# A convolution with attention over its taps on one core: outputs as tiles of 64 rows, the scores in the middle of a step, and the next conv in one block

## The chip, the cores and the metric

One Trainium2 chip, one of its cores. The metric is device time in microseconds (us), the median of several runs. "Step", "row pair" and "image" are units of this kernel and are explained below.

## What is computed

For each of 8 images (256 channels, 64 x 64): normalise in 32 groups of channels, then a 3 x 3 convolution whose patches are weighted, per position, channel and tap, by 1 + tanh of a sum of two small branches; the image is added to the result.

```
xn  = group_norm(x)                                     # 32 groups of 8 channels
yc  = relu(w_c1 @ xn + b_c1);      c = w_c2 @ yc + b_c2       # 256 -> 64 -> 256, per position
yd  = relu(conv3x3(xn, w_d1)+b_d1); d = w_d2 @ yd + b_d2      # 256 -> 64 -> 9 taps, per position
out[o] = x[o] + sum over channel n, tap k of  W[o,n,k] * patch(xn)[n,k] * (1 + tanh(d[k] + c[n]))
```

## The kernel before

An image is cut into four row pairs (q = 0 to 3) of 16 image rows: even and odd rows are two blocks (b = 0, 1) of 512 positions. A block has nine steps, one for each tap (k = 0 to 8), so a row pair has 18 steps (e = 0 to 17) and an image 72. 256 channels are two halves of 128 partitions (h for the inputs, m for the outputs).

A step g passes through these places:
- **TensorE scores** (L785): two matmuls with 64 rows of weights each, `dsel` by `dpart`, which add the difference of two taps' d to what stands in PSUM (`sc`). One half of the array writes bank h = 0, the other h = 1. At k = 0 two f32 matmuls (L781, two passes each) first write c. Scores of step g wait until tanh of g - 1 has read `sc`.
- **ACT tanh** (L397), two activations from `sc` to `t`. It waits for the scores and for gate of the step before.
- **VectorE gate** (L646): u = (t + 1) * xn shifted by the tap. It waits for both tanh.
- **ACT high** (L404): uh, the f16 part of u; **VectorE low** (L654): ul = u - uh. Both have four buffers. VectorE's order is gate(g), low(g - 1), extra work; ACT's tanh(g), high(g - 1), extra work.
- **TensorE outputs** (L805): wh by uh, wh by ul, wl by uh for two h and two m, 12 matmuls of 128 rows by 128 columns and 512 positions, into two banks `acc`. It waits for low of the step (`lo_done`).

TensorE's order at step g is: scores of step g + 4 (LEAD = 4), some block of the next row pair, outputs of step g. After nine steps VectorE **drains** `acc` (L666) into `osb`, two instructions of 512 columns; the first waits for `summed` (all of m = 0 added), the second for `used` (the step is done), and TensorE's first outputs of the next block wait for `drained`. The drains stand after step 3 (of the block before) and step 12.

The blocks for the next row pair are written out by hand into steps: on TensorE the conv (L826, 72 matmuls of 128 rows by 64 columns, in pairs that write different partitions) half at e = 0 and half at e = 5, `row_sums` (L836, f32, two passes) at 8, `channel_slots` (L845, 12 matmuls) at 9, `tap_products` (L854, f32) at 10, and in q = 1 the group mean (L861) at 12 and variance (L866) at 14 of the next image. On ACT: `x_high` (L414) at 3 and 5, `rows_high` (L408) at 7, 9, 11, 16, `keep_m12` (L418) at 10, `hidden_d` (L422) at 12, `hidden_c` (L427, L430, three activations) at 13, `tap_bias` (L436) at 14. On VectorE: `normalise` (L601) at 2, `x_low` (L614) at 5 and 7, `split_taps` (two instructions each, L624 to L634; the last writes `dpart`) at 14 and 15, and in q = 1 two `stats` (L557) at each of steps 5 to 12. POOL makes the conv's row windows (L291, L296), each gated by `lo_done` of a step. SyncE loads `osb` with the image's rows, stores it after `drained`, and loads the next image after `xn_done`.

Of the kernel before, what the change touches and what calls it, by code (L numbers as in the profile page):

```python
# [34 lines left out]
ALU = mybir.AluOpType  # L35
# [3 lines left out]
P = 128  # L39
TAPS = 9  # L40

ORDER = (4, 0, 1, 2, 3, 5, 6, 7, 8)
# [18 lines left out]
ROW_SUMS_AT, CHANNEL_AT, TAP_PRODUCTS_AT = 8, 9, 10  # L61
MEAN_AT, VAR_AT = 12, 14
# [4 lines left out]
def build(nc, x, w_d1, w_c1, w_out, w_c2, w_d2, vecs, delta, group_avg, row_mix, out):  # L67
    B, C, R, COLS = x.shape
    H = C // P
# [18 lines left out]
    with ExitStack() as ctx:  # L88
# [6 lines left out]
        def sem(name):  # L95
            return ctx.enter_context(nc.semaphore(name))
# [128 lines left out]
        lo_done = sem("lo_done")  # L225
        used = sem("used")
# [154 lines left out]
        def _(act):  # L381
# [73 lines left out]
            def step(i, l, last):  # L455
                q, e = divmod(l, STEPS)
                g, p = IMG * i + l, PAIRS * i + q
                tanh(g, l)
                if not (isinstance(g, int) and g == 0):
                    high(g - 1, (l - 1) % IMG)  # L460
                if isinstance(p, int) and p == 0 and e == 1:
                    rows_high(1, 1, 3)
                if not (last and q >= PAIRS - 2):
                    if e in ROWS_HIGH_AT:
                        rows_high(p + 2, (q + 2) % PAIRS, ROWS_HIGH_AT.index(e))
                if e in X_HIGH_AT and not (last and q == PAIRS - 1):
                    x_high(p + 1, (q + 1) % PAIRS, X_HIGH_AT.index(e))
                if e == M12_AT and not (last and q == PAIRS - 1):
                    keep_m12(p + 1)
                if e == HIDDEN_D_AT and not (last and q == PAIRS - 1):  # L470
                    hidden_d(p + 1)
                if e == HIDDEN_C_AT and not (last and q == PAIRS - 1):
                    hidden_c(p + 1)
                if e == TAP_BIAS_AT and not (last and q == PAIRS - 1):
                    tap_bias(p + 1)
# [14 lines left out]
        def _(dve):  # L490
# [126 lines left out]
            def split_taps(p, q):  # L617

                dve.wait_ge(dsb_done, p + 1)
                nc.vector.tensor_copy(dhi[:, 0], dsb[:]).then_inc(dstep, 1)  # L624
                dve.wait_ge(dstep, 3 * p + 1)
                nc.vector.scalar_tensor_tensor(out=dsb[:], in0=dhi[:, 0], scalar=vec[:, 6:7], in1=dsb[:],
                                               op0=ALU.mult, op1=ALU.add).then_inc(dstep, 1)

            def split_taps_2(p, q):

                dve.wait_ge(dstep, 3 * p + 2)
                nc.vector.tensor_copy(dhi[:, 1], dsb[:]).then_inc(dstep, 1)
                dve.wait_ge(dstep, 3 * p + 3)
                nc.vector.scalar_tensor_tensor(out=dpart[:, q % 2], in0=dhi[:, 1], scalar=vec[:, 7:8], in1=dsb[:],  # L634
                                               op0=ALU.mult, op1=ALU.add).then_inc(dpart_done, 1)
# [21 lines left out]
            def drain(p, b):  # L657
# [49 lines left out]
            split_taps(0, 0)  # L707
            split_taps_2(0, 0)

            def step(i, l, last):  # L710
                q, e = divmod(l, STEPS)
                g, p = IMG * i + l, PAIRS * i + q
                if e == 0:

                    dve.wait_ge(xn_done, p + 1)
                if q == 1 and e == STATS_AT + CHUNKS // 2 and not last:

                    dve.wait_ge(bn_done, i + 2)
                gate(g, l)
                if not (isinstance(g, int) and g == 0):  # L720
                    low(g - 1, (l - 1) % IMG)
                if e == DRAIN_AT and not (isinstance(p, int) and p == 0):
                    drain(p - 1, 1)
                if e == TAPS + DRAIN_AT:
                    drain(p, 0)
                if e == NORMALISE_AT:
                    if q < 2:
                        normalise(i, p + 2, q + 2)
                    elif not last:
                        normalise(i + 1, p + 2, q - 2)  # L730
                if e == SPLIT_TAPS_AT and not (last and q == PAIRS - 1):
                    split_taps(p + 1, q + 1)
                if e == SPLIT_TAPS_AT + 1 and not (last and q == PAIRS - 1):
                    split_taps_2(p + 1, q + 1)
                if e in X_LOW_AT and not (last and q == PAIRS - 1):
                    x_low(p + 1, (q + 1) % PAIRS, X_LOW_AT.index(e))
                if not last:

                    if q == 1 and STATS_AT <= e < STATS_AT + CHUNKS // 2:
                        stats(i + 1, 2 * (e - STATS_AT))  # L740
                        stats(i + 1, 2 * (e - STATS_AT) + 1)
                    if q == 1 and e == STATS_AT + CHUNKS // 2:
                        chan_stats(i + 1)
                    if q == 1 and e == DEV_AT:
                        group_dev(i + 1)
                    if q == 2 and e == 0:
                        group_eps(i + 1)
                    if q == 2 and e == 1:
                        group_root(i + 1)
# [11 lines left out]
            drain(PAIRS * B - 1, 1)  # L761
# [3 lines left out]
        def _(pe):  # L765
# [22 lines left out]
            def outputs(g, l, n):  # L788

                q, e = divmod(l, STEPS)  # L790
                b, k = divmod(e, TAPS)
                tap = ORDER[k]

                rows = slice(1 if q == 0 and b == 0 and tap // 3 == 0 else 0,
                             BR - 1 if q == PAIRS - 1 and b == 1 and tap // 3 == 2 else BR)
                pe.wait_ge(lo_done, g + 1 + LO0)
                for m in range(H):
                    if k == 0:

                        pe.wait_ge(drained, 2 * (n - 1) + m + 1 + DR0)  # L800
                    cols = slice(m * P, (m + 1) * P)
                    into = acc[:, m, :].rearrange("p (r c) -> p r c", c=COLS)[:, rows]
                    for h in range(H):
                        for j, (w, v) in enumerate(((wh, uh), (wh, ul), (wl, uh))):
                            ins = nc.tensor.matmul(into, w[:, h, tap, cols], v[:, l % 4, rows, h, :],  # L805
                                                   start=(k == 0 and h == 0 and j == 0),
                                                   stop=(k == TAPS - 1 and h == H - 1 and j == 2),
                                                   skip_group_check=True)
                    if k == TAPS - 1 and m == 0:
                        ins.then_inc(summed, 1)  # L810
                ins.then_inc(used, 1)

# [75 lines left out]
            def image(i, last):  # L888
                for q in range(PAIRS):
                    final = last and q == PAIRS - 1  # L890
                    for e in range(STEPS):
# [3 lines left out]
                        if not (last and l + LEAD >= IMG):  # L895
                            scores(g + LEAD, la, p + (1 if e + LEAD >= STEPS else 0))
                        if not final:
# [3 lines left out]
                            if e in CONV_AT:  # L901
                                count = len(slots) // len(CONV_AT)
                                conv_slots(p + 1, (q + 1) % PAIRS, CONV_AT.index(e) * count, count,
                                           i + 1 if q == 2 and not last else None)
                            if e == ROW_SUMS_AT:
                                row_sums(p + 1)
# [3 lines left out]
                            if e == TAP_PRODUCTS_AT:  # L910
                                tap_products(p + 1)
# [5 lines left out]
                        outputs(g, l, 2 * p + e // TAPS)  # L917
# [61 lines left out]
```

## Time and profile before

| | |
|---|---|
| median of 3 runs | 2256.02 us (2255.66 to 2256.06) |
| the profiled execution | 2256.84 us, of which the span of its instructions 2254.8 us |
| busy in the span | TensorE 2172.6 us (96%), VectorE 1806.5 (80%), ACT 1583.8 (70%), POOL 700.6 (31%) |
| mean granted TensorE clock | 0.992 |
| one image in the middle | about 271 us, 67 to 68.6 us a row pair |

Busy shares are means over the span. TensorE's matmuls are pipelined: one of 512 positions is shown as lasting some 380 ns, but they start 216 ns apart, so starts are to be read rather than durations. A tile written as 64*128 has 64 rows and 128 columns of weights.

### The profile page before, as it was taken

Reading aid. Unit: us, or ns where it says so; the run is one execution under the profiler, and the core shown is the slowest. Engines: PE = TensorE matmul, PEld = TensorE weight load, DVE = VectorE, ACT = ScalarE, POOL = GpSimd, SP = SyncE. Lnnn points to the kernel's source line nnn. Section 1 sums busy time; section 2 is a strip of 40 time slices with the busy share of each in tenths; the row PEclk is TensorE's granted clock in tenths of the full one; section 3 lists DMA queues with packets and bytes.
Section 4 is the critical chain, followed back from the end, with each engine's and each line's share of the span. In section 5 each row is a group of like instructions: output and inputs, shape, how many; then the busy total and the mean of one; then the engine's idle time right before and its main releaser. Section 6 shows DMA issues by size and latency. Waiting matters only on the chain.

```text
span 2254.8 us, 34241 instructions
## 1 busy us (share of the span) xinstructions
PE 2172.6 (96%) x11168; PEld 880.8 (39%) x11168; DVE 1806.5 (80%) x1822; ACT 1583.8 (70%) x2117; POOL 700.6 (31%) x513
## 2 busy tenths in 40 slices
PE   2599999999999999999999999999999999999998
PEld 1244444343444444444344444444444443444333
DVE  7679777897778977788877987789777897777776
ACT  1577777777776777776777767777777777776765
POOL 1533333333333333333333333233333233333100
PEclk9699999999999999999999999999999999999999
DMA  3012111201113101131101311102111201111101
GB/s 143 19 37 76 38 38 39 95 19 38 38 39 113 38 2 37 39 112 38 38 5 36 113 38 38 39 25 89 38 38 39 94 20 38 38 38 38 38 10 47
DMA packets 27755, 107.03 MB, mean 47 GB/s; under 512 B 1824, under 2 KB 2464, under 8 KB 27296
## 3 DMA queue, kind: packets, MB, share of 16 engines
q1 hardware_dynamic: 27264, 104.47, 12.7%
q8 instruction: 101, 1.65, 0.3%
q14 instruction: 102, 0.84, 0.1%
q10 hardware_dynamic: 288, 0.07, 0.0%
HBM read 70.98 MB, written 33.55 MB: 46 GB/s over the span
## 4 chain that ended last, share of the span: by engine, by line
PE 94%; DVE 2%; issue 2%; POOL 1%; ACT 1%; DVEq 0%; ACTq 0%; POOLq 0%
PE acc L805 66%; PE yp L826 11%; PE sc L785 8%; PE sc L781 3%; PE yp L845 2%; PE yp L854 2%; PE yp L836 1%; ACT t L397 0%; DVE bnst L557 0%; DVE u L646 0%; POOL xt L291 0%; POOL xn L313 0%; DVE ul L654 0%; DVE wpart L510 0%; DVE xt L291 0%
## 5 line engine op out<-in xcount | busy, mean ns | idle before, releaser
L397 ACT ACTIVATE t<-sc,vec 128x512 f32<-128x512 f32 x1152 | 713.1, 658 | 598.7 <-PE sc L785 497.1
L646 DVE SCALAR_TENSOR_TENSOR u<-t,xn 128x1024 f32<-128x1024 f32 x576 | 701.9, 1219 | 406.6 <-ACT t L397 404.4
L805 PE MATMUL acc<-uh,wh 128*128 128x512 f16 (+1 forms) x2304 | 873.2, 379 | 3.1 <-DVE osb L666 3.1
L805 PE MATMUL acc<-ul,wh 128*128 128x512 f16 (+1 forms) x2304 | 868.1, 377 | 0.0
L805 PE MATMUL acc<-uh,wl 128*128 128x512 f16 (+1 forms) x2304 | 868.1, 377 | 0.0
L654 DVE TENSOR_TENSOR ul<-u,uh 128x1024 f16<-128x1024 f32 x576 | 710.0, 1233 | 0.1
L291 POOL TENSOR_TENSOR xt<-xn 128x528 f32<-128x528 f32 x248 | 383.4, 1547 | 791.8 <-DVE ul L654 527.0
L404 ACT ACTIVATE uh<-u 128x1024 f16<-128x1024 f32 x576 | 609.1, 1058 | 0.5 <-PE acc L805 0.5
L296 POOL TENSOR_TENSOR xtl<-xt,xth 128x528 f16<-128x528 f32 x248 | 302.0, 1218 | 568.8 <-DVE ul L654 563.4
L805 PEld LDWEIGHTS acc<-uh,wh 128*128 128x128 f16 x2304 | 225.4, 98 | 358.4 <-issue 122.7
L805 PEld LDWEIGHTS acc<-uh,wl 128*128 128x128 f16 x2304 | 225.4, 98 | 267.0
L805 PEld LDWEIGHTS acc<-ul,wh 128*128 128x128 f16 x2304 | 225.7, 98 | 221.0 <-issue 20.5
L785 PE MATMUL sc<-dpart,dsel 64*128 64x512 bf16 x1152 | 227.6, 387 | 11.5 <-ACT t L397 8.2
L826 PE MATMUL yp<-xth,wdh 128*64 128x512 f16 x768 | 153.0, 394 | 10.0 <-DVE xtl L296 10.0
L408 ACT ACTIVATE xth<-xt 128x1056 f16<-128x1056 f32 x128 | 138.4, 1081 | 28.1 <-DVE xt L291 19.5
L785 PEld LDWEIGHTS sc<-dpart,dsel 64*128 64x128 bf16 x1152 | 56.6, 93 | 242.9 <-issue 221.0
L826 PE MATMUL yp<-xtl,wdh 128*64 128x512 f16 x768 | 151.1, 390 | 0.0
L826 PE MATMUL yp<-xth,wdl 128*64 128x512 f16 x768 | 151.1, 389 | 0.0
L666 DVE SCALAR_TENSOR_TENSOR osb<-acc,wdescale,osb 128x512 f32<-128x512 f32 x128 | 89.7, 740 | 6.3 <-PE acc L805 6.3
L781 PE MATMUL sc<-yc,wc 64*128 64x512 f32 x256 | 75.5, 649 | 6.1 <-DVE dpart L634 6.1
L557 DVE BATCH_NORM_STATS2 bnst<-xraw 128x6 f32<-128x512 f32 x128 | 81.2, 679 | 0.0
L614 DVE TENSOR_TENSOR xcl<-xn,xch 128x1024 f16<-128x1024 f32 x64 | 77.8, 1217 | 0.0
(73 smaller groups left out, 825.5 us busy)
## 6 DMA issues: line engine op xcount, KB each, us to landing
xraw<-in_x_dram SPq DMA_DIRECT2D x32, 1024.0 KB, 8.9
osb<-in_x_dram SPq DMA_DIRECT2D x32, 1024.0 KB, 5.2
out_dram<-osb SPq DMA_DIRECT2D x32, 1024.0 KB, 4.0
wstage<-in_w_out_dram SPq DMA_DIRECT2D x1, 1280.0 KB, 13.9
osb<-in_w_out_dram SPq DMA_DIRECT2D x1, 1024.0 KB, 15.3
uh<-in_w_d_dram SPq DMA_DIRECT2D x1, 576.0 KB, 3.7
dsel<-in_delta_dram SPq DMA_DIRECT2D x1, 576.0 KB, 11.9
gavg<-in_group_avg_dram ACTq DMA_DIRECT2D x1, 64.0 KB, 3.5
```

The lines of the kernel that those rows point to most:

```text
L291: return eng.tensor_tensor(xt[:, c % XT_SLOTS, part], flat(rows_of(q, first))[:, part], flat(rows_of(q, second))[:, part], op)
L296: return eng.tensor_tensor(flat(xtl[:, q % 2, w])[:, part], xt[:, c % XT_SLOTS, part], flat(xth[:, q % 2, w])[:, part], ALU.subtract)
L397: nc.scalar.activation(t[:, :, h, :], sc[:, h, :].rearrange("p (r c) -> p r c", c=COLS), ACT.Tanh, bias=vec[:, 2 + h:3 + h]).then_inc(t_do ...
L404: nc.scalar.activation(flat(uh[:, l % 4]), u[:, l % 2], ACT.Copy).then_inc(hi_done, 1)
L408: nc.scalar.activation(flat(xth[:, q % 2, WINDOWS[c]]), xt[:, c % XT_SLOTS], ACT.Copy).then_inc(xth_done, 1)
L646: nc.vector.scalar_tensor_tensor(out=u[:, l % 2].rearrange("p (r c) -> p r c", c=COLS), in0=t[:].rearrange("p r h c -> p (r h) c"), scalar ...
L654: nc.vector.tensor_tensor(flat(ul[:, l % 4]), u[:, l % 2], flat(uh[:, l % 4]), ALU.subtract).then_inc(lo_done, 1)
L666: nc.vector.scalar_tensor_tensor(out=rows, in0=acc[:, m, :].rearrange("p (r c) -> p r c", c=COLS), scalar=wdescale[:, 2:3], in1=rows, op0= ...
L781: nc.tensor.matmul(sc[:, h, :], wc2[rows, :], yc[rows, (b + h) % 2, :], start=True, stop=False, skip_group_check=True)
L785: nc.tensor.matmul(sc[:, h, :], dsel[rows, b, k, :], dpart[rows, q % 2, :], start=False, stop=True, skip_group_check=True).then_inc(s_done, 1)
L805: ins = nc.tensor.matmul(into, w[:, h, tap, cols], v[:, l % 4, rows, h, :], start=(k == 0 and h == 0 and j == 0), stop=(k == TAPS - 1 and ...
L826: ins = nc.tensor.matmul(yp[M * half:M * half + M, 0 if pair[0] == 0 else 1, :], (wdh, wdh, wdl)[j][:, c, h, k, :], (xth, xtl, xth)[j][:, ...
```

## The change

- `outputs` is called twice a step (turn 0 and 1). Each call has 12 matmuls of 64 rows: the lower half of the partitions adds into one bank, the upper half into the other, and in turn 1 the banks are swapped. Turn 1 waits for a new semaphore `turned`, which turn 0's last matmul sets. Which half starts with which bank alternates with k. `outputs_last` keeps the form of before for the last four steps of all.
- The scores of step g + 4 stand between the two turns, and `row_sums` after them at e = 2.
- The conv of the next row pair is one block of 72 matmuls at e = 0; `tap_products` and then `channel_slots` are at 9; the variance at 16.
- ACT: both `x_high` at 3, `rows_high` at 6, 8, 10, 15, `keep_m12` at 4, `hidden_d` at 7, `tap_bias` and then `hidden_c` at 12.
- VectorE: drains at 2 and 11, both instructions waiting for `used`; `normalise` at 2, in q = 0 also at 3 and in q = 1 none; both `x_low` at 3; the four instructions of `split_taps` one each at 12 to 15; `stats` by a table; `chan_stats` at 11, `group_eps` and `group_root` at 1 and 2 of q = 2.

```
-DRAIN_AT = 3
-NORMALISE_AT = 2
-STATS_AT, DEV_AT = 5, 16
-X_HIGH_AT, X_LOW_AT = (3, 5), (5, 7)
-ROWS_HIGH_AT = (7, 9, 11, 16)
+DRAIN_AT = 2
+NORMALISE_AT, NORMALISE_LAST_AT = 2, 3
+STATS = {0: 1, 1: 1, 2: 3, 3: 4, 4: 1, 5: 1, 6: 1, 7: 1, 8: 1, 9: 1, 10: 1}
+CHAN_AT, DEV_AT, EPS_AT, ROOT_AT = 11, 16, 1, 2
+X_HIGH_AT, X_LOW_AT = 3, 3
+ROWS_HIGH_AT = (6, 8, 10, 15)
-M12_AT, HIDDEN_D_AT, HIDDEN_C_AT, TAP_BIAS_AT = 10, 12, 13, 14
-SPLIT_TAPS_AT = 14
-CONV_AT = (0, 5)
-ROW_SUMS_AT, CHANNEL_AT, TAP_PRODUCTS_AT = 8, 9, 10
-MEAN_AT, VAR_AT = 12, 14
+M12_AT, HIDDEN_D_AT, TAP_BIAS_AT, HIDDEN_C_AT = 4, 7, 12, 12
+SPLIT_TAPS_AT = 12
+ROW_SUMS_AT, TAP_PRODUCTS_AT, CHANNEL_AT = 2, 9, 9
+MEAN_AT, VAR_AT = 12, 16
...
                 for m in range(H):
-                    if m == 0:
-                        dve.wait_ge(summed, 2 * p + b + 1)
+                    if last and m == 0:
+                        dve.wait_ge(summed, 1)
                     else:
                         dve.wait_ge(used, TAPS * (2 * p + b + 1) + USED0)
...
+            def outputs(g, l, n, turn):
+                k, rows = l % TAPS, output_rows(l)
+                if turn == 0:
+                    pe.wait_ge(lo_done, g + 1 + LO0)
+                else:
+                    pe.wait_ge(turned, g + 1)
+                for h in range(H):
+                    for j, (w, v) in enumerate(((wh, uh), (wh, ul), (wl, uh))):
+                        for half in range(2):
+                            m = (k + turn + half) % 2
+                            part = slice(M * half, M * half + M)
+                            first = k == 0 and turn == 0 and h == 0 and j == 0
+                            if first:
+                                pe.wait_ge(drained, 2 * (n - 1) + m + 1 + DR0)
+                            ins = nc.tensor.matmul(
+                                acc[:, m, :].rearrange("p (r c) -> p r c", c=COLS)[:, rows],
+                                w[part, h, ORDER[k], m * P:(m + 1) * P], v[part, l % 4, rows, h, :],
+                                start=first, stop=False, skip_group_check=True)
+                ins.then_inc(used if turn == 1 else turned, 1)
...
+                        outputs(g, l, n, 0)
+                        scores(g + LEAD, la, p + (1 if e + LEAD >= STEPS else 0))
+                        if not final:
+                            if e == ROW_SUMS_AT:
+                                row_sums(p + 1)
+                        outputs(g, l, n, 1)
```

## Rows read from the trace of the kernel before

**Rows 1.** The page: the span, busy time by engine, the chain of waits by line.
```profile
span 2254.8 us, 34241 instructions
...
PE 2172.6 (96%) x11168; PEld 880.8 (39%) x11168; DVE 1806.5 (80%) x1822; ACT 1583.8 (70%) x2117; POOL 700.6 (31%) x513
...
PE acc L805 66%; PE yp L826 11%; PE sc L785 8%; PE sc L781 3%; PE yp L845 2%; PE yp L854 2%; PE yp L836 1%; ACT t L397 0%; DVE bnst L557 0%; DVE u L646 0%; POOL xt L291 0%; POOL xn L313 0%; DVE ul L654 0%; DVE wpart L510 0%; DVE xt L291 0%
```
**Rows 2.** Busy time by stretch: conv block to conv block, around q = 1.
```profile
1246.56:1315.13 68.57, 68.57 (x354) 27.96 (x353) 64.07 (x78) 49.29 (x67) 22.50 (x17) 1.00 0.26 93
```
**Rows 3.** The chain in order of time in one row pair: start, us, what.
```profile
1335.38 4.14 PE yp L826 x36
...
1348.57 1.05 PE yp L836 x2
...
1352.54 1.42 PE yp L845 x12
...
1363.64 0.32 PE sc L785 x2
1363.96 2.70 PE acc L805 x12
...
1369.67 1.06 PE sc L781 x4
```
**Rows 4.** Timeline around one scores pair: start, us, instruction.
```profile
1002.39 0.38 PE L805 MATMUL acc<-uh,wl 128*128 128x512 f16 x1
...
1002.71 0.39 PE L785 MATMUL sc<-dpart,dsel 64*128 64x512 bf16 x2
...
1003.03 0.39 PE L805 MATMUL acc<-uh,wh 128*128 128x512 f16 x1
...
1003.21 1.24 ACT L397 ACTIVATE t<-sc,vec 128x512 f32<-128x512 f32 x2 [2.12 <-PE sc L785]
```
**Rows 5.** Timeline of TensorE within a conv block.
```profile
996.11 0.38 PE L826 MATMUL yp<-xtl,wdh 128*64 128x512 f16 x2
996.33 0.38 PE L826 MATMUL yp<-xth,wdl 128*64 128x512 f16 x2
```
**Rows 6.** Weight loads by line and form: busy us, mean ns.
```profile
L805 PEld LDWEIGHTS acc<-ul,wh 128*128 128x128 f16 x2304 | 225.7, 98 | 221.0 <-issue 20.5
...
L785 PEld LDWEIGHTS sc<-dpart,dsel 64*128 64x128 bf16 x1152 | 56.6, 93 | 242.9 <-issue 221.0
```
**Rows 7.** Timeline: a drain (two instructions) and the weight load that waited for the first.
```profile
743.25 1.40 DVE L666 SCALAR_TENSOR_TENSOR osb<-acc,wdescale,osb 128x512 f32<-128x512 f32 x2
...
744.04 0.10 PEld L805 LDWEIGHTS acc<-uh,wh 128*128 128x128 f16 x1 [0.42 <-DVE osb L666]
```
**Rows 8.** Timelines of ACT: a turn with rows_high, and steps 13 of a row pair.
```profile
1193.29 1.24 ACT L397 ACTIVATE t<-sc,vec 128x512 f32<-128x512 f32 x2 [0.68 <-DVE u L646]
...
1196.36 1.24 ACT L397 ACTIVATE t<-sc,vec 128x512 f32<-128x512 f32 x2
...
1352.65 1.24 ACT L397 ACTIVATE t<-sc,vec 128x512 f32<-128x512 f32 x2 [1.04 <-PE sc L785]
...
1354.75 0.78 ACT L427 ACTIVATE yc<-yp,vec,wdescale 128x512 f32<-128x512 f32 x1
1355.54 1.56 ACT L430 ACTIVATE yc<-yp,vec,wdescale 64x512 f32<-64x512 f32 x2
```
**Rows 9.** Timelines of VectorE: gates, and the last part of split_taps.
```profile
1192.04 1.22 DVE L646 SCALAR_TENSOR_TENSOR u<-t,xn 128x1024 f32<-128x1024 f32 x1
...
1353.92 1.23 DVE L646 SCALAR_TENSOR_TENSOR u<-t,xn 128x1024 f32<-128x1024 f32 x1 [0.24 <-ACT t L397]
1355.06 1.22 DVE L654 TENSOR_TENSOR ul<-u,uh 128x1024 f16<-128x1024 f32 x1
...
1365.32 1.56 DVE L634 SCALAR_TENSOR_TENSOR dpart<-dhi,vec,dsb 128x512 bf16<-128x512 bf16 x1
1366.81 1.21 DVE L646 SCALAR_TENSOR_TENSOR u<-t,xn 128x1024 f32<-128x1024 f32 x1
```

More of the change, by code:

```diff
@@ L225, in build @@
         lo_done = sem("lo_done")
+        turned = sem("turned")
         used = sem("used")
@@ L463, in step @@
                 if not (last and q >= PAIRS - 2):
[L464 to L475, printed above, removed]
+                    for c in range(WIN):
+                        if e == ROWS_HIGH_AT[c]:
+                            rows_high(p + 2, (q + 2) % PAIRS, c)
+                if not (last and q == PAIRS - 1):
+                    if e == X_HIGH_AT:
+                        x_high(p + 1, (q + 1) % PAIRS, 0)
+                        x_high(p + 1, (q + 1) % PAIRS, 1)
+                    if e == M12_AT:
+                        keep_m12(p + 1)
+                    if e == HIDDEN_D_AT:
+                        hidden_d(p + 1)
+                    if e == TAP_BIAS_AT:
+                        tap_bias(p + 1)
+                    if e == HIDDEN_C_AT:
+                        hidden_c(p + 1)
             for l in range(ROLL):
@@ L706, in _ @@
             weights_low(2)
-            split_taps(0, 0)
-            split_taps_2(0, 0)
+            for part in range(4):
+                split_taps(0, 0, part)
             def step(i, l, last):
@@ L715, in step @@
                     dve.wait_ge(xn_done, p + 1)
-                if q == 1 and e == STATS_AT + CHUNKS // 2 and not last:
+                if q == 1 and e == CHAN_AT and not last:
                     dve.wait_ge(bn_done, i + 2)
@@ L725, in step @@
                     drain(p, 0)
[L726 to L749, printed above, removed]
+                if q == 0 and e == NORMALISE_AT:
+                    normalise(i, p + 2, 2)
+                if q >= 2 and e == NORMALISE_AT and not last:
+                    normalise(i + 1, p + 2, q - 2)
+                if e == X_LOW_AT and not (last and q == PAIRS - 1):
+                    x_low(p + 1, (q + 1) % PAIRS, 0)
+                    x_low(p + 1, (q + 1) % PAIRS, 1)
+                if q == 0 and e == NORMALISE_LAST_AT:
+                    normalise(i, p + 3, 3)
+                if SPLIT_TAPS_AT <= e < SPLIT_TAPS_AT + 4 and not (last and q == PAIRS - 1):
+                    split_taps(p + 1, q + 1, e - SPLIT_TAPS_AT)
+                if q == 1 and e in STATS and not last:
+                    done = sum(n for c, n in STATS.items() if c < e)
+                    for c in range(done, done + STATS[e]):
+                        stats(i + 1, c)
             for l in range(ROLL):
@@ L894, in image @@
                         la = (l + LEAD) % IMG
-                        if not (last and l + LEAD >= IMG):
-                            scores(g + LEAD, la, p + (1 if e + LEAD >= STEPS else 0))
+                        n = 2 * p + e // TAPS
                         if not final:
@@ L900, in image @@
                                 pe.wait_ge(dsb_done, p + 1)
[L901 to L906, printed above, removed]
+                                conv_slots(p + 1, (q + 1) % PAIRS, 0, len(slots), i + 1 if q == 2 and not last else None)
+                            if e == TAP_PRODUCTS_AT:
+                                tap_products(p + 1)
                             if e == CHANNEL_AT:
```

70 lines of the change are left out of this document (40 added, 30 removed).

## The prediction

> **What bounds the kernel now.** I read the page first [rows 1]: TensorE is busy 96% of a 2254.8 us span and holds 94% of the chain of waits, mostly the output matmuls of L805; read that as "TensorE sets the end", not as "TensorE runs at its peak". The split by row pair says the same: even in the stretch with the statistics, where VectorE is busiest, it has 64.07 us of work against 68.57 [rows 2]. So the question is where TensorE loses time, and the chain in order of time gives it [rows 3]. A plain step is 0.32 us of scores and 2.70 us of outputs, 3.02 us for 13 slots of 512 columns. One slot is 0.216 us ((2.70 - 0.32) / 11), so 13 need 2.81. The rest is at the borders: from the last output (tile 128*128) to the scores (64*128) is 0.32 us, from the scores pair back again 0.32 [rows 4], each some 0.10 longer than a slot. Two changes of tile shape per step cost 0.20 us, over 576 steps 116 us. The granted clock is 1.00 in that stretch [rows 2], the upper level (2.4 GHz), so none of it is clock.
>
> **The change, part by part.**
>
> *Outputs as 64-row tiles.* Twelve matmuls become 24, which run as 12 pairs, each half of the array feeding its own accumulator. The trace has no run of such f16 pairs. From below: the scores are one such pair, to two banks, and take one slot plus a border [rows 4]; the conv's pairs (tiles of 64 columns) start 0.22 us apart, with two loads to the slot [rows 5]. From above: the whole conv is 4.14 us for 18 pairs, 0.230 each with its borders, some 0.226 without. A 64-row load lasts 93 ns against 98 for a full one, and the two of a pair start together [rows 6, 4]. I take 0.216: aligned rows read like today's. Both ends stay for the range.
>
> *The scores amid the step* now sit between two half steps of the same tile shape: both borders go.
>
> *The new wait* (`turned`). The second half writes bank b from the rows that wrote bank a, so it waits for the last pair of the first half. That pair's end is 0.38 us after its start, a wait on another engine let TensorE go some 0.04-0.05 us after the release [rows 7]: 0.44 in all. The scores' slot between them hides 0.43. The load behind the wait then isn't loaded ahead; after today's borders that costs about 0.01 more. I take 0.02 a step; bounds 0 and 0.10 (a border like today's). Queued behind the waiting load are this half's matmuls and the next step's; lo_done is signalled early enough that only TensorE's own time is lost.
>
> A plain step becomes 12 x 0.216 + 0.216 + 0.02 = 2.83, 0.193 less. The last four steps keep the old form: 572 x 0.193 = **110.4 us off**.
>
> *What now stands between 64-row tiles.* row_sums and tap_products are full tiles and took the shape border for nothing; each block is 1.05 us [rows 3]. Moved into the step, row_sums pays two borders of its own, +0.21. Tap products plus channel slots (1.05 + 1.42) have three borders instead of the one that they add now, +0.22. The conv in one block has two borders and two slower first loads where the two blocks added as much: 0. Group mean and variance, 14 in all, get two borders each where now they have none, +0.21 each. The f32 scores at k = 0 (1.06 us [rows 3]) may now have their first weights loaded ahead: -0.05 x 64 (from 0 to -0.10). Sum 31 x 0.43 + 2.9 - 3.2 = **13 us back**. TensorE alone: 2256.8 (the profiled execution) - 110.4 + 13.1 = **2159.5**.
>
> *The loop behind the scores.* Here I expect the second cost. tanh starts 0.50 after scores [rows 4]; gate starts 1.27 after tanh, and the next tanh 1.25 after gate [rows 8, 9], so the loop turns in 2.5 us, under 2.83. gate plus low take 2.26 on VectorE (1.13 each to the next start). But scores(g+4) overwrite what tanh(g+3) reads, and must find it ended, 1.24 plus 0.05 for the semaphore after its start, so there is only about 1 us to lose. At ACT's step 12 the change puts tap_bias and the three hidden_c activations (0.78 + 1.56) together, the latter behind channel_slots. Times from the start of scores 12:
> - Last output pair of step 8 starts at 1.32 (0.24 + 5 x 0.216), has ended at 1.71; tap products start at 1.63 (a border), channel slots at 2.69 (two passes of 0.53), their last pair at 3.81 (1.42 less the border out), ended 4.20. hidden_c runs 4.22 to 6.6 (0.78 + 1.56): tanh 13 starts at 6.59, where 5.9 (scores 13 + 0.50) was to be had.
> - Scores 13 at 5.43 (3.81 + a border + 6 slots), 14 at 8.26, 15 at 11.09, 16 due at 13.92.
> - gate 13 at 7.86 (6.59 + 1.27), low 12, then the second part of split_taps, 1.49 to the next start as the last part's [rows 9]: gate 14 at 11.61, tanh 15 at 12.85, ended with its semaphore 14.14: scores 16 wait **0.22**.
> - gate 15 at 14.32 (11.61 + 2.26 + a cast of 0.45); tanh 16 at 15.91, as rows_high at step 15 makes ACT's turn 3.06 [rows 8]: scores 17 wait **0.23**.
> - gate 16 at 18.07 (the last part of split_taps, 1.49): tanh 17 at 19.31: the next pair's scores 0 wait **0.57**.
> So 1.0 us a row pair, 0.56 where the group mean holds TensorE for 0.45 us anyway. dpart itself is ready at 18.1 (gate 15, low 14, the last part), two before scores 0 need it. Of 31 row pairs with a next one, seven have a group mean: 24 x 1.0 + 7 x 0.56 = **28 us**. What was late stays late by no more than this: step 0's conv lets tanh and gate catch up. This cost is coupled: whatever lengthens TensorE's steps is first taken out of it. Bounds 0 (the taps' late steps find slack that I miss) and 35.
>
> *Work moved on VectorE and ACT.* The drains, at steps 2 and 11 instead of 3 and 12, now both wait for the block's last step, since both banks fill to the end: in the times above released at 1.73, 0.7 each [rows 7], both banks free at 3.2. At step 9 TensorE is in tap products and channel slots until 4.1, at step 0 in the conv's 8.3: hidden. In the last pair there is no such cover, and it waits 1.7 us twice, about as now. Nine of 16 statistics (0.60 each), both x_low (1.13 each), both x_high and the last normalise go to steps 0 to 3, where the 8.3 us conv keeps scores 4 away: VectorE's extras there are 9 us (9 x 0.60 + 2 x 1.13 + 1.3), with four turns of 2.5 it is 19, and scores 0 to scores 4 are 4 x 2.83 + 0.9 + 8.3 = 20.5 apart; seven more at 2.26 + 0.60 = 2.86 a step against 2.83 cost nothing visible. SyncE's store and load hang on drained as before, a step earlier. POOL's windows stay tied to the same steps, and its last one (behind low 16) is some steps ahead of the conv that reads it. 0 us.
>
> *A page's rule against the change.* The trace first: on full tiles each weight load starts with the matmul ahead of it, and a slot is still 0.216, so loads of the rows in use are hidden [rows 4, 6]. The Trainium skill, TensorE: Matmul & The Clock Gate, Part 3 (packing small matmuls), says that a weight load overlaps matmuls in flight only when its row group differs. By it a pair could not hide its loads, which is rival 5 below; this trace, with 0.216 a slot on full tiles, speaks against it.
>
> **Sum.** 2159.5 + 28 = 2187.5 on the profiled execution (2256.8, span 2254.8); the median of the runs is 0.8 lower, so **2187 us**.
>
> **Rivals.**
> 1. *The loop costs nothing* (hidden_c and the taps absorbed): 2159, and 2148 if the wait is hidden too. For it: today's trace shows hardly any such wait; against: today hidden_c and tap_bias stand in different steps. 0.15.
> 2. *A pair takes 0.226, as the conv's do on average.* 6,864 x 0.010 = +69, less the 28 of the loop, which vanish: 2230. For it: the conv; against: its own slots of 0.22. 0.12.
> 3. *The other side: a pair takes over 0.230* (two 128-column loads a slot, twice the weights of the conv's). TensorE alone has 97 us in hand over 6,864 pairs, so from 0.230 on the change is slower: at 0.24, 2159 + 6,864 x 0.024 = 2324. 0.09.
> 4. *VectorE falls behind in the statistics' pair*, or the half step keeps a border (the scores are bf16, the outputs f16), or the wait costs 0.10 a step: 572 x 0.08 = 46, less 28: 2205; to 2220 with both. 0.08.
> 5. *Weight loads of rows in use are exposed*, 93 ns [rows 6] a pair: 6,864 x 0.093 = 638 on 2159, about 2800. Against it: full tiles hide theirs. 0.01.
> Likeliest, 2175 to 2203: 0.55.
>
> **The numbers.** The range takes rivals 1, 2 and 4 in: 2150 to 2232; outside are 3, 5 and the far end of 1, under 2 in 10. A measurement here tells some 0.2% (4.5 us) from nothing. Faster 0.88, within 0.2% 0.02, slower 0.10.
>
> **What would show it.** Output pairs starting 0.216 apart; no border around scores; about 0.45 us from the last pair of the first half to the second half; a plain step of 2.83. Conv as one block of 8.3. Waits of the scores for tanh at steps 12 to 14, about 1 us a row pair. If pairs start 0.226 or more apart, or the scores wait elsewhere, the sum is wrong.

## The result and the profile after

The changed kernel takes 2233.1 us (median of 4 runs, 2225.0 to 2234.2) against 2255.84 (4 runs, 2255.0 to 2256.1): ratio 0.9892, 95% interval 0.9869 to 0.9916. It is 22.7 us faster where 69 were forecast, and 1 us outside the range.

The page of the kernel after (its profiled execution took 2232.5 us):

```profile
span 2230.5 us, 48424 instructions
...
PE 2089.6 (94%) x18032; PEld 884.0 (40%) x18032; DVE 1783.2 (80%) x1822; ACT 1593.8 (71%) x2117; POOL 707.1 (32%) x513
...
q8 instruction: 156, 2.56, 0.5%
q14 instruction: 102, 0.84, 0.1%
...
PE 92%; issue 5%; DVE 2%; ACT 1%; POOL 1%; ACTq 0%; DVEq 0%; POOLq 0%
```

TensorE has 83 us less work than in [rows 1], 2089.6 for 2172.6, but the span is only 24 shorter: 141 us of it are now outside TensorE's work, where there were 82, and 5% of the chain is "issue", time in which an engine waited for nothing that the profile shows. So one part of the change gave what it was to give, and something else took most of it back.

**What came as forecast.** The chain in order of time in an undisturbed row pair (start, us, what), to be read against [rows 3]:

```profile
1339.17 1.32 PE acc L832 x12
1340.49 1.06 PE yp L879 x2
1341.55 1.42 PE yp L870 x12
1342.96 1.40 PE acc L832 x12
1344.37 0.22 PE sc L787 x2
1344.58 2.61 PE acc L832 x24
1347.19 0.22 PE sc L787 x2
...
1358.51 0.86 PE sc L783 x4
```

A plain step is 0.22 + 2.61 = 2.83 us, from one scores pair to the next (3.02 before). TensorE's own timeline around one scores pair, answering to [rows 4]:

```profile
1349.64 0.38 PE L832 MATMUL acc<-uh,wl 64*128 64x512 f16 x2
1349.86 0.38 PE L787 MATMUL sc<-dpart,dsel 64*128 64x512 bf16 x2
1350.09 0.39 PE L832 MATMUL acc<-uh,wh 64*128 64x512 f16 x2
1350.32 0.38 PE L832 MATMUL acc<-ul,wh 64*128 64x512 f16 x2
```

Pairs start 0.215 apart, there is no border before the scores (1349.64 to 1349.86), and the second half starts 0.45 after the last pair of the first (1349.64 to 1350.09): the wait for `turned` is as long as forecast and the scores' slot hides all but 0.01 to 0.02 of it. The row pair from 1304.80 to 1369.37 takes 64.57 us.

**Where the time went.** Busy time by stretch, one image, conv block to conv block (start:end, length; busy of TensorE, its weight loads, VectorE, ACT, POOL; granted clock, DMA share, GB/s), as in [rows 2]:

```profile
1163.67:1239.39 75.72, 66.73 (x566) 28.15 (x568) 52.76 (x52) 47.61 (x66) 22.26 (x17) 0.93 0.23 85
1239.39:1304.80 65.41, 65.41 (x571) 27.62 (x572) 59.44 (x70) 49.56 (x68) 23.60 (x17) 1.00 0.09 34
1304.80:1369.37 64.57, 64.57 (x566) 27.20 (x568) 52.70 (x52) 49.56 (x68) 21.99 (x16) 1.00 0.09 34
1369.37:1435.60 66.23, 63.60 (x564) 27.11 (x564) 54.21 (x52) 51.60 (x70) 21.98 (x16) 1.00 0.09 33
```

Three of the four row pairs are full of TensorE's work or nearly; q = 0 has 9 us without any and a lower clock, q = 3 has 2.6 us without any. In images 1 to 6, q = 0 takes 73.6 to 77.0 us; in image 7, which has no next image to load and lies outside the loop, it takes 63.6. The mean of the six is 75.4, 11.8 more; with the 2.6 to 3.0 of q = 3 that is some 14.5 us an image, six times: 87 us. The chain through that place:

```profile
1160.03 1.16 PE acc L832 x12
1161.19 2.48 issue
1163.67 8.22 PE yp L851 x72
...
1175.84 0.49 ACT m L420
1176.32 4.92 issue
1181.24 0.07 ACTq L484
...
1181.39 4.77 issue
1186.16 0.05 ACT t L399
```

Two things are to be seen. At 1161.19 TensorE stands 2.48 us before the conv: there its own loop over the images ends (L946), and the code behind the branch is not there yet: in each of the six images a packet of instructions starts 1.0 us behind this branch, and the next instruction comes after 3.4 to 3.9. And from 1176.32 ACT stands 4.92, lets a few instructions of its sequencer go, and stands another 4.77 before the next tanh: L484 is ACT's loop, which closes behind step ROLL - 1 = 4. VectorE closes its own in the same place. The branch itself was taken at 1174.24, so ACT's next instruction came 7.0 us behind it (5.7 to 7.0 over the images, VectorE 5.4 to 6.1); in the kernel before the same branches cost ACT 2.95 to 3.3 and VectorE 2.8 to 3.1. What differs is seen in SyncE's queue (start, us, what), first in the kernel after, then in the kernel before, whose ACT branch is at 1180.27:

```profile
1172.41 2.45 SPq L254 DMA_DIRECT2D xraw<-in_x_dram  x4
...
1246.28 2.27 SPq L252 DMA_DIRECT2D xraw<-in_x_dram  x4
```

and in the stretches around (same columns as above):

```profile
1163.60:1178.40 14.80, 14.73 (x136) 6.96 (x136) 10.99 (x12) 3.80 (x6) 4.60 (x3) 1.00 0.72 260
1178.40:1183.30 4.90, 0.07 (x2) 0.00 (x0) 0.00 (x0) 0.00 (x0) 0.23 (x1) 1.00 1.02 400
1183.30:1193.50 10.20, 6.05 (x24) 2.11 (x26) 4.71 (x4) 5.40 (x7) 2.38 (x2) 0.50 0.14 56
```

The next image (four DMAs of 1 MB) is issued 2 us ahead of ACT's branch, and while ACT waits for its code the DMA engines are full, 400 GB/s. The trace's packets show the code waiting too: in the kernel before a packet of instructions starts 0.6 to 0.8 us behind ACT's branch, here the first one 3.1 to 4.0 us behind it, in all six images. TensorE starts nothing from 1178.12 to 1187.45, and its clock falls to the lower level (0.50, 1.2 GHz) for 10.2 us. Over the whole kernel 65 us run at that level between 94 and 2227, where the kernel before has none between 98.6 and 2252. The load waits for the image's last `normalise`, which the change moved from q = 1, step 2 to q = 0, step 3; the page's number of instruction packets in q8 went from 101 (1.65 MB) to 156 (2.56 MB), which fits the longer code of 24 matmuls a step, while q14's stayed at 102.

### The profile page after: what moved, and what is told of

It is laid out like the page before. It is cut to its first block, busy times and chain, and to the rows that moved or that the text cites. A ratio compares the mean times of both kernels' runs of the same rounds, so it can differ in the third digit from the quotient of the medians.

```text
span 2230.5 us, 48424 instructions
## 1 busy us (share of the span) xinstructions
PE 2089.6 (94%) x18032; PEld 884.0 (40%) x18032; DVE 1783.2 (80%) x1822; ACT 1593.8 (71%) x2117; POOL 707.1 (32%) x513
## 3 DMA queue, kind: packets, MB, share of 16 engines
q8 instruction: 156, 2.56, 0.5%
## 4 chain that ended last, share of the span: by engine, by line
PE 92%; issue 5%; DVE 2%; ACT 1%; POOL 1%; ACTq 0%; DVEq 0%; POOLq 0%
PE acc L832 66%; PE yp L851 12%; PE sc L787 6%; PE sc L783 3%; PE yp L870 2%; PE yp L861 2%; PE yp L879 2%; PE acc L806 0%; DVE bnst L562 0%; POOL xt L293 0%; ACT t L399 0%; ACT uh L406 0%; POOL xn L315 0%; DVE wpart L515 0%; DVE xt L293 0%
## 5 line engine op out<-in xcount | busy, mean ns | idle before, releaser
L832 PE MATMUL acc<-uh,wh 64*128 64x512 f16 x4576 | 873.9, 378 | 2.4 <-DVE osb L668 2.4
L832 PE MATMUL acc<-ul,wh 64*128 64x512 f16 x4576 | 867.1, 375 | 0.0
L832 PE MATMUL acc<-uh,wl 64*128 64x512 f16 x4576 | 866.7, 375 | 0.0
L293 POOL TENSOR_TENSOR xt<-xn 128x528 f32<-128x528 f32 x248 | 363.2, 1465 | 838.3 <-DVE ul L656 635.4
L298 POOL TENSOR_TENSOR xtl<-xt,xth 128x528 f16<-128x528 f32 x248 | 328.7, 1326 | 483.0 <-DVE ul L656 477.7
L832 PEld LDWEIGHTS acc<-uh,wh 64*128 64x128 f16 x4576 | 223.0, 94 | 432.7 <-PE acc L832 161.7
L832 PEld LDWEIGHTS acc<-uh,wl 64*128 64x128 f16 x4576 | 223.9, 94 | 268.2 <-issue 3.5
L832 PEld LDWEIGHTS acc<-ul,wh 64*128 64x128 f16 x4576 | 224.6, 95 | 199.8 <-issue 2.8
L619 DVE TENSOR_TENSOR xcl<-xn,xch 128x1024 f16<-128x1024 f32 x64 | 100.7, 1613 | 0.0
L851 PEld LDWEIGHTS yp<-xth,wdh 128*64 128x64 f16 x768 | 44.2, 110 | 80.1 <-issue 42.5
```

The source lines that it names most:

```text
L293: return eng.tensor_tensor(xt[:, c % XT_SLOTS, part], flat(rows_of(q, first))[:, part], flat(rows_of(q, second))[:, part], op)
L298: return eng.tensor_tensor(flat(xtl[:, q % 2, w])[:, part], xt[:, c % XT_SLOTS, part], flat(xth[:, q % 2, w])[:, part], ALU.subtract)
L619: nc.vector.tensor_tensor(centre(xcl, b), inside(q, b), centre(xch, b), ALU.subtract).then_inc(xcl_done, 1)
L832: ins = nc.tensor.matmul(acc[:, m, :].rearrange("p (r c) -> p r c", c=COLS)[:, rows], w[part, h, ORDER[k], m * P:(m + 1) * P], v[part, l % ...
L851: ins = nc.tensor.matmul(yp[M * half:M * half + M, 0 if pair[0] == 0 else 1, :], (wdh, wdh, wdl)[j][:, c, h, k, :], (xth, xtl, xth)[j][:, ...
```

## The experiments

The theory: ACT's and VectorE's loop branches now fetch their code behind the image load, and TensorE's own branch is no longer covered. The rival: the load or the waits for tanh have nothing to do with it and the blocks' new places are at fault. Four kernels run together first (the kernel before took 2253.34 us beside them). Nothing is left out of the computation in any kernel here. A gain or loss against the change is the difference of the two ratios, times 2255.8. Gaps of TensorE are given from one start to the next, with the slot of 0.216 in them; "issue" in a chain is without it.

**The load issued later, the branches as they are.** Edit:

```
-                    sp.wait_ge(xn_done, PAIRS * i + PAIRS)
+                    sp.wait_ge(d_done, PAIRS * i + 2)
```

> The changed kernel, except that SyncE starts the next image's load only after tap_products of step 9 in q = 0, six steps later. Theory A (the code of ACT and VectorE behind their loop branches, at step 5 of q = 0, is fetched behind the 4 MB of the image's load that starts at step 3): ACT goes on 3 us after its branch instead of 6 to 7, nothing is late after it, the q = 0 row pairs fall from 74 to 77 us to about 64, the time from 2233 to about 2160; what TensorE loses at its own branch (2.5 to 3 us an image) stays. Theory B (ACT is late for a reason in the order of the work at steps 4 and 5, such as keep_m12 behind the conv, or the branch itself): the gap at step 5 stays at some 10 us and the time within 5 us of 2233.

2185.86 us, ratio 0.9702 (0.9688 to 0.9715), some 43 us better than the change as it was. ACT at the same branch (start, us, instruction, idle before):

```profile
1156.63 0.60 ACT L420 ACTIVATE m<-yp 128x512 f32<-128x512 f32 x1
1160.47 1.24 ACT L399 ACTIVATE t<-sc,vec 128x512 f32<-128x512 f32 x2 [3.24 <-issue]
```

and the stretch of that wait:

```profile
1157.23:1160.47 3.24, 2.15 (x24) 0.88 (x20) 0.93 (x1) 0.00 (x1) 1.30 (x1) 1.00 0.03 8
```

With the DMA engines at 8 GB/s, the tanh comes after 3.24 us of idle time instead of 9.84; a packet of instructions starts within 0.6 us of the branch, and ACT's next instruction comes 2.9 to 3.2 us behind it, as in the kernel before. The load's part in the delay is thereby shown. The time missed its expectation by 26 us: ACT's undisturbed 3 us were still seen by the scores (gaps of 2.6 to 2.7), as between step 0's conv and step 9 no block now covers them, and TensorE's gap stayed.

**The loops closed elsewhere, the load as it is.** Edit: `ROLL = 5` becomes `ROLL = 12`; ACT and VectorE then close their loops behind step 11.

> The changed kernel with the loops of ACT and VectorE closing at step 12 of q = 0 instead of step 5; the image's load stays where it is. Theory A: the branch now comes some 25 us after the load has started and is not late: as with the later load, about 2160. Theory B (a stall tied to steps 4 and 5): 2233. If the branch itself is what costs, at step 12 instead of 5 it costs as much as before: some 2225 to 2240, with ACT late at step 12.

2166.05 us, 0.9613 (0.96 to 0.9626), some 63 us better, 6 us above the expectation. ACT around its branch at 1164.7:

```profile
1164.62 1.24 ACT L399 ACTIVATE t<-sc,vec 128x512 f32<-128x512 f32 x2
...
1167.41 1.24 ACT L399 ACTIVATE t<-sc,vec 128x512 f32<-128x512 f32 x2 [0.58 <-PE sc L787]
```

The load is still issued at q = 0, step 3 (1141.76), 23 us ahead of the branch, and runs at 340 GB/s without harm, so it is enough here to keep the two apart. ACT's 2.4 to 2.7 us lie where it would have waited for scores in any case; the q = 0 pairs take 63.6 us, one 65.2. TensorE's gap before the conv, 2.8 to 3.4 us, stays.

**TensorE's loop closed behind the conv.** Edit: the conv of q = 0 is called at the loop's end.

```
-                            if e == 0:
+                            if e == 0 and q > 0:
...
             with pe.Fori(0, B - 1) as i:
                 image(i, False)
+                conv_at(PAIRS * i + PAIRS, 0, None)
```

> The changed kernel with TensorE's loop closing just behind the conv block of q = 0, step 0, instead of ahead of it. Theory: the 3.4 to 3.9 us of TensorE's branch show as 2.5 to 3 us of idle time since only a half step is queued ahead of it; behind the conv more matmuls are queued and the idle time goes: 7 x 2.7 = 19 us less, about 2214, the stall of ACT at step 5 as it is. Rival: the queue holds too little either way, or the branch waits for the matmuls ahead of it: within 4 us of 2233.

2219.43 us, 0.9846 (0.9833 to 0.986), some 10 us better; q = 3 pairs are down to 63.6. But the gap did not go, it moved behind the conv and shrank from 2.8 to 3.3 us to 1.9 to 2.8. The chain there:

```profile
1157.92 8.15 PE yp L851 x72
1166.07 1.68 issue
1167.75 1.59 PE acc L832 x12
```

The expectation that the conv's 8 us cover the branch was wrong. My reading: only what is already queued when the branch is reached covers it, and the conv's matmuls come two to a slot, so that the queued ones are done in half the time of as many full tiles. No run isolates that.

**Both: load later and TensorE's loop behind the conv.**

> The changed kernel with the later load and TensorE's loop closing behind the conv. Theory A with the branch theory: no row pair longer than 65.5 us from the second on, clock at its upper level from the warm-up to the end, 7 x 257.2 + 89 + 64 + 65 + 64 + 57 = about 2142. If the two stalls are one and the same: no better than the later load alone.

2178.56 us, 0.9666 (0.9653 to 0.9679), short of the expectation by 36 us: with the load away, gaps of 1.5 to 1.9 and 2.4 to 2.8 us an image remain. Both engines' bare branches still show in places without cover.

**The loops in places with cover.** TensorE's loop closes behind the channel slots of q = 0, step 9 (its code is split into `ahead` and `behind` that point), ACT's and VectorE's behind step 11; the load as in the change. The kernel before took 2255.76 beside this and the next three.

```
-ROLL = 5
+ROLL = 12
...
+            ahead(0, False)
             with pe.Fori(0, B - 1) as i:
-                image(i, False)
-            image(B - 1, True)
+                behind(i, False)
+                ahead(i + 1, False)
+            behind(B - 1, True)
```

> The changed kernel with the loops of ACT and VectorE closing at step 12, and TensorE's behind channel_slots of step 9, where its queue holds the half step, tap_products and channel_slots: 1.3 + 1.06 + 1.55 = 3.9 us of matmuls against 3.4 to 4.0 us for the branch. Theory (the branch is reached as soon as the half step's wait is over, and its code must come while the queue lasts): idle time at the branch 0 to 0.4 us, no stretch at the lower clock after the warm-up, 2166 less 7 x 2.8 less a little: 2142 to 2147. Rival (the queue holds too few instructions of this kind, whatever stands there): 1.5 to 2 us idle as with the loop closing behind the conv, 2155 to 2160.

**2150.88 us**, 0.9533 (0.952 to 0.9546), the fastest kernel of the study, 4 us above the upper expectation. One image by row pairs:

```profile
1123.70:1187.86 64.16, 63.81 (x566) 27.59 (x568) 54.97 (x55) 49.51 (x68) 22.27 (x17) 1.00 0.27 101
...
1317.84:1381.44 63.60, 63.60 (x566) 27.20 (x568) 51.85 (x48) 49.14 (x67) 22.02 (x16) 1.00 0.10 34
```

The row pairs q = 1 and 2 are those of the change to 0.01 us, q = 0 fell from 75.72 to 64.16 and q = 3 from 66.23 to 63.60. TensorE's branch still takes 3.4 to 3.8 us; it is hidden behind the queued slots but for 0.5 to 0.9 us an image, by which the q = 0 pairs (64.1 to 64.5) exceed that of image 7 (63.6). No stretch between 96 and 2147 is at the lower clock.

**The parts of `split_taps` two and two.** On top of the last kernel, parts 0 and 1 at step 13, 2 and 3 at step 15, as before the change they stood in pairs:

```
-                if SPLIT_TAPS_AT <= e < SPLIT_TAPS_AT + 4 and not (last and q == PAIRS - 1):
-                    split_taps(p + 1, q + 1, e - SPLIT_TAPS_AT)
+                if e in (13, 15) and not (last and q == PAIRS - 1):
+                    for part in (0, 1) if e == 13 else (2, 3):
+                        split_taps(p + 1, q + 1, part)
```

> The kernel with the loops closing at steps 9 and 12, and the parts of split_taps in pairs, as before the change: the first two at step 13, the last two at 15. Theory P (a part with two inputs in SBUF lasts 1.55 us where a POOL instruction is already running when it starts, and 0.75 where it starts within 0.03 us of low, ahead of POOL): each follows a cast of 0.45 again and lasts 1.55; by the working of the prediction the scores wait for tanh 0.67, 0.23 and 0.83 us a row pair, some 1.7 us, 40 to 55 us in all. Rival (their length has another reason, the place in the loop is harmless): 0.75 each, and no difference of over 5 us.

2203.35 us, 0.9768 (0.9755 to 0.9782): 52.5 us slower than the kernel above, within the expected 40 to 55. The profile's groups by form of the kernel after (count, busy us and mean ns, idle before):

```profile
L629 DVE SCALAR_TENSOR_TENSOR dsb<-dhi,vec,dsb 128x512 f32<-128x512 bf16 x32 | 24.8, 775 | 0.0
```

and of this one:

```profile
L629 DVE SCALAR_TENSOR_TENSOR dsb<-dhi,vec,dsb 128x512 f32<-128x512 bf16 x32 | 49.2, 1538 | 1.1
```

The same instruction lasts half as long in the change (the last part, which writes `dpart`, 0.774 against 1.531). VectorE in the kernel after:

```profile
1347.81 1.22 DVE L656 TENSOR_TENSOR ul<-u,uh 128x1024 f16<-128x1024 f32 x1
1348.94 0.75 DVE L629 SCALAR_TENSOR_TENSOR dsb<-dhi,vec,dsb 128x512 f32<-128x512 bf16 x1
```

POOL there:

```profile
1349.11 1.64 POOL L298 TENSOR_TENSOR xtl<-xt,xth 128x528 f16<-128x528 f32 x1 [3.52 <-DVE ul L656]
```

VectorE with paired parts:

```profile
1260.43 0.42 DVE L626 CAST dhi<-dsb 128x512 bf16<-128x512 f32 x1
1260.88 1.56 DVE L629 SCALAR_TENSOR_TENSOR dsb<-dhi,vec,dsb 128x512 f32<-128x512 bf16 x1
```

and POOL with them:

```profile
1260.59 1.30 POOL L298 TENSOR_TENSOR xtl<-xt,xth 128x528 f16<-128x528 f32 x1 [3.40 <-DVE ul L656]
```

The low of each step releases POOL. Directly behind low, the part starts before POOL (1348.94 against 1349.11), lasts 0.75, and POOL's operation is stretched to 1.64. Behind the cast it starts when POOL already runs (1260.88 against 1260.59) and lasts 1.56, POOL's staying at 1.30. The two edits differ in the cast ahead as well as in POOL, so a case with the cast and without POOL is needed, and the kernel before has one: its last row pair prepares no windows, POOL is idle, and behind the same cast the part lasts 0.75:

```profile
2171.82 0.42 DVE L624 CAST dhi<-dsb 128x512 bf16<-128x512 f32 x1
2172.27 0.75 DVE L626 SCALAR_TENSOR_TENSOR dsb<-dhi,vec,dsb 128x512 f32<-128x512 bf16 x1
```

It is the same in every case of `before`, `after` and `taps_paired`: 0.74 to 0.75 us with POOL idle or starting later, 1.55 to 1.67 with POOL at work when the part starts. The gate, which has one input in SBUF and one (`t`) in PSUM, takes 1.22 with POOL at work or not.

This also decides on the loop behind the scores: with parts of 1.5 us the row pairs q = 0 to 2 take 65.5, 67.2 and 66.5 us, where the change has 65.4 at q = 1 and 64.6 at q = 2, and the loop costs time as the prediction's mechanism says.

**Only the tiles of 64 rows.** The kernel before with `outputs` in two halves of 64-row tiles, `turned` between them, the scores ahead of both and drains that wait for the whole step; everything else in its old place:

```
-                        outputs(g, l, 2 * p + e // TAPS)
+                        outputs(g, l, 2 * p + e // TAPS, 0)
+                        outputs(g, l, 2 * p + e // TAPS, 1)
```

> The kernel before with only the outputs changed: two half steps of 64-row tiles with the wait between them and nothing else there, the scores ahead of both as before, drains waiting for the whole step. Theory: the border around the scores goes (0.20 us), but from the last pair of a half step to the next half is 0.44 us instead of a slot of 0.216, so a plain step is 3.03 to 3.05 against 3.02; the blocks between pay more borders, 1 us a row pair, and TensorE's branch shows 2 us more an image: 2285 to 2305, slower than before. So the gain is that of the scores' place. Rival (the tiles alone bring the gain, the wait is hidden): about 2.83 a step, 2180.

2316.24 us, 1.0267 (1.0252 to 1.0283): slower. The chain:

```profile
1131.61 0.21 PE sc L782 x2
1131.83 1.31 PE acc L805 x12
1133.14 0.05 issue
1133.19 1.47 PE acc L805 x12
```

A step is 0.22 + 1.31 + 0.05 + 1.47 = 3.05 us, where the change has 2.83: 0.22, one slot, is what the scores between the halves are worth, and without them the new tiles gain nothing over 3.02. The step is as expected; the time is above the expectation by 11 to 31 us. TensorE's branch shows as gaps of 2.9 to 3.3 us ahead of the scores, of which the expectation had 2, and I put the rest down to the blocks, which now have borders that the old tiles shared; no run isolates that.

**The load early in the old kernel.** Three kernels, each with the kernel before as the base: the last `normalise` at q = 0, step 3 (beside the kernels above); a control with `ROLL = 6`; and both edits (these two beside 2255.44).

```
+                if q == 0 and e == 3:
+                    normalise(i, p + 3, 3)
```

> The kernel before with only the last normalise moved from q = 1, step 2 to q = 0, step 3, so that the next image's load starts just ahead of the loop branches of ACT and VectorE at step 5. Theory A: ACT goes on 6 to 7 us after its branch instead of 3.0 to 3.3 in this kernel too; TensorE has the second half of the conv (4.1 us) at step 5 to cover some of it: 1 to 4 us an image late, 2262 to 2285. Rival (the collision needs something of the changed kernel): gap 3 us, 2256.

2255.58 us, 0.9999 (0.999 to 1.0008). That tells nothing for or against: SyncE first waits for the drain's store and issued the load at 1187.4, 8 us after ACT's branch (1179.4), so nothing met.

> The control for the next: the kernel before with the loops of ACT and VectorE closing at step 6 instead of 5. The branch of ACT takes some 3 us as at step 5, but no conv block covers it there: 0.5 to 2 us an image late, 2258 to 2270.

2269.49 us, 1.0059 (1.0042 to 1.0076): moving the branch by one step costs 14 us by itself. It leaves the cover that it had, and it also gets longer: ACT's next instruction comes 4.1 to 5.6 us behind the branch, where the kernel before has 2.95 to 3.3, without an image load in flight. Why, no run shows.

> The kernel before with the loops closing at step 6 and the last normalise at q = 0, step 3, so that the image's load starts in the same microseconds as ACT's branch, ahead of it or just behind. Theory A: ACT goes on 5 to 7 us after its branch instead of 3, and an image takes 2 to 5 us more than with the loops at step 6 alone: 15 to 35 us above that control. Rival (the collision needs something else of the changed kernel): the control's time within 4 us and a gap of 3 us.

2279.0 us, 1.0106 (1.0089 to 1.0123), 9.5 us over its control, where 15 to 35 were expected and at most 4 by the rival. SyncE's queue:

```profile
1197.11 2.54 SPq L252 DMA_DIRECT2D xraw<-in_x_dram  x4
```

The load now comes 0.3 us behind ACT's branch (1196.8) and ahead of VectorE's (1199.0). VectorE's next instruction comes 5.5 to 6.2 us behind its branch, 3.3 to 4.0 in the control; ACT, which asked first, is nearly as in the control (5 to 5.7 against 4.1 to 5.6). So the collision is not a property of the new kernel; that who is late depends on who asks before the load is my reading of these two engines. It is a weak run as to the size.

## Why the prediction was wrong

The forecast was 2187, the time is 2233. By its steps:

- **The tiles of 64 rows, the scores amid, `turned`: right.** 0.215 a pair for 0.216, a hidden wait of 0.01 to 0.02, a step of 2.83; `rows64_only` shows that the tiles alone gain nothing: what they save at the borders goes into the wait, unless the scores hide it. A pair of 0.226 and more (rivals 2, 3 and 5, 0.22 of the chances) did not come about, also where each pair loads two full sets of 128 columns. The conv's average of 0.226, on which rival 2 rested, is a mixture of 0.215 to 0.216 and 0.225 to 0.230, by the column at which a window is read (last section).
- **What stands between the tiles: nearly right.** A step with row sums takes 3.97, 1.14 more than a plain one (0.95 before); one with tap products and channel slots 5.41, 2.58 more (2.36 before in two steps); the conv 8.15 to 8.26. The f32 scores and the step behind them take 6.49, 0.83 more than two plain steps, where they took 6.99, 0.95 more: 0.12 off instead of the 0.05 that I took, 64 times. Row pair q = 2, worked out in this way, is 64.58 and took 64.57. TensorE alone was to be 2158.7 on the median; with the branches covered the kernel takes 2150.9 (0.9533 x 2255.8 = 2150.5). Of the 8 us, 4 to 5 are the f32 scores; what the others are stays open.
- **The loop behind the scores: 28 us forecast, nothing seen.** The mechanism stands: with parts of 1.5 us it costs 52.5 us (`taps_paired`). What failed is the size of a term. I took 1.49 for each of the two long parts from [rows 9], where a cast stood ahead and POOL was at work; spread one to a step behind low they last 0.75, so gate 14 came 2.94 behind gate 13 (1346.67 to 1349.61) instead of 3.75, and the scores of steps 16, 17 and 0 never waited. tanh 13 did start 6.6 us behind scores 12, as worked out. The `x_low` operations went the other way (1.61 on average for 1.22, now that a POOL operation is at work in about half of them); hidden behind the conv.
- **"Work moved on VectorE and ACT: 0 us", and no term for the loops' ends: this failed, and by 82 us.** I wrote that SyncE's store and load hang on `drained` as before. That holds for `osb`; the next image's load hangs on the image's last `normalise`, which I moved on VectorE and counted there (1.3 us) without following its semaphore to the 4 MB which it releases. And I had not looked at the loops' ends at all: no busy time is shown for a branch, and before the change it lay under blocks. From the change as it was (0.9892) closing ACT's and VectorE's loops behind step 11 gives 63 us (0.9613), TensorE's behind step 9 another 18 (0.9533), each ratio taken of 2255.8; from the median 2233.1 to 2150.5 it is 82.6. The load's own share in the 63, taken from the other side, is 43 (`load_later`, 0.9702). The other 20 are what `load_later` still loses in its q = 0 pairs: ACT's and VectorE's bare branches and what these cost in clock.
- **The rivals.** Rival 2 gives 2230, near the time, by a mechanism which the timeline excludes. Rival 5, which I hung on the rule of the Trainium skill, TensorE: Matmul & The Clock Gate, Part 3, is excluded too: the pairs' loads go to rows in use, and the pairs start 0.215 apart all the same. Rival 1 (the loop costs nothing, 2159, or 2148 with the wait hidden) is what the kernel does once its branches are covered. Rival 4 did not come: the statistics' row pair takes 65.41 us and is full of TensorE's work. Nor did the other side.

So two errors partly cancelled: 28 us too much for the loop and 8 for TensorE, 82 too little for code and load: 2187 - 28 - 8 + 82 = 2233.

The Trainium skill, Advanced Engine Details and Errata, ISA Cache, says that code is cached in lines of 16 KB or 256 instructions, and two such lines. One of the profile's two instruction queues agrees: q8's 2.56 MB in 156 packets are 16.4 KB each; q14's 0.84 MB in 102 are 8.2 KB each, half of that. That a jump back over an image's code finds none of it there is not shown directly, but it fits the packet of instructions that starts behind the branches. The Trainium skill, on the same page, Control Flow Timing, gives a compare-and-branch about 108 ns. Here, with the fetch behind it, the next instruction came 2.4 to 5.6 us later with no image load in flight, and the measurement decides. On the parts, the Trainium skill, GPSIMD Engine Reference, Specifications, says that GpSimd's SBUF interfaces are shared with VectorE and that VectorE instructions with two SBUF inputs contend for them. The trace agrees: the part has two, and its 0.75 against 1.56 us here is the size; which of the two started first decides who pays.

What stays open: why ACT waits twice (4.92 and 4.77 us; 1.13 and 1.97 with the load later). The packets show only that behind the first few of instructions none starts from 1179.93 to 1184.48, when the load has come to its end, and that the tanh comes 1.7 us after that. Open too is what of the 63 us is the lower clock alone; no run keeps one without the other.

## What to carry to other kernels

Follow every moved instruction to what it releases, the DMAs of other queues too, and give each loop's end a line of its own in the sum: some 3 us an engine and turn in this kernel, which needs queued work of the other engines at just that place and no large transfer in flight. Where an operation's duration is taken from a row, look at what ran beside it on the neighbouring engine, and ask whether it still does in the new place. When the sum of the parts is right and the time isn't, compare row pairs of one kind (here q = 0 of images 1 to 6 with that of image 7): the difference names the place.

## What the runs showed of the hardware

Between a loop's branch and its engine's next instruction lay 2.4 to 3.3 us on ACT, 2.8 to 3.2 on VectorE and 3.4 to 4.1 on TensorE, in the kernel before, the change and most variants; without an image load in flight it was also 4.1 to 5.6 on ACT and 3.3 to 4.0 on VectorE (`before_roll_6`), 3.8 to 4.2 on VectorE (`rows64_only`) and once 4.7 on TensorE (`pe_roll`). With an image load at 400 GB/s on the DMA engines ACT's is 5.7 to 7.0, and the tanh behind it came 10.6 to 11.9 us after the branch. TensorE's branch lasts as long in the kernel before; there the last step's 12 matmuls, 2.6 us, were ahead of it, now the last half step's, 1.3 us in pairs, and 2.4 to 2.9 us of it are seen as idle time instead of 0.8 at most. A VectorE operation of 512 columns with two inputs in SBUF took 0.75 us, and 1.55 where a POOL operation already ran. f16 pairs of 64 rows by 128 columns start 0.215 us apart with both weight loads hidden. The conv's pairs read rows of 66 f16 columns, one row of each half h in turn, from column k on, so that they begin 0, 2 and 4 bytes into the tile's row for h = 0 and 132, 134 and 136 for h = 1; medians from pair to pair are 0.216, 0.228 and 0.225 us for the first three, 0.225, 0.228 and 0.215 for the others. In these six cases the pairs are at the outputs' pace where that number is a multiple of 8. A wait on another tile's last pair, through a semaphore of TensorE's own, cost 0.44 to 0.45 us from that pair's start.
